# A post-norm decoder layer on one core: the residuals of two attentions added by identity matmuls in PSUM

**Trace summary.** One profiled execution on the slowest core, in us unless ns is written; L12 is line 12 of the kernel. 1 busy time (PEld: TensorE's weight loads), 2 busy tenths in 40 slices (PEclk: granted clock), 3 DMA queues, 4 the chain that ended last, 5 costly groups with the idle time before them and its releaser, 6 DMA issues.

```text
span 282.6 us, 7100 instructions
## 1 busy us (share of the span) xinstructions
PE 231.9 (82%) x2283; PEld 176.4 (62%) x2283; DVE 220.3 (78%) x616; ACT 190.7 (67%) x420; POOL 179.9 (64%) x168
## 2 busy tenths in 40 slices
PE   6988999887889797669857789979989995979940
PEld 3777777675654354234524475669889995968930
DVE  7785999998899999998996469835455672769884
ACT  4597998754899579776664558316667781757863
POOL 7043474543037675489957877777777777677874
PEclk9999999998999979989999799997999996899995
DMA  6694481011500000019914113433434436374564
GB/s 198 231 255 98 83 228 39 2 42 61 161 4 2 0 0 2 5 51 326 337 38 121 48 59 113 133 91 90 124 89 121 115 88 215 94 216 117 175 200 139
DMA packets 38597, 31.89 MB, mean 113 GB/s; under 512 B 12864, under 2 KB 31552, under 8 KB 38432
## 3 DMA queue, kind: packets, MB, share of 16 engines
q1 hardware_dynamic: 34608, 23.90, 29.8%
q0 software_dynamic: 3520, 7.27, 7.5%
q10 hardware_dynamic: 432, 0.27, 0.3%
HBM read 19.95 MB, written 11.47 MB: 111 GB/s over the span
## 4 chain that ended last, share of the span: by engine, by line
DVE 32%; PE 27%; issue 12%; POOL 11%; DMA 8%; ACT 5%; SPq 3%; DVEq 0%; POOLq 0%
POOL x_srt L1968 7%; PE psum L986 6%; PE psum L995 5%; DMA k_heads<-x_srt 4%; DVE prob_sums L1497 4%; DVE maxes L1491 4%; PE psum L569 2%; DMA y_tok<-k_heads,y_rows 2%; DVE prob_sums L1411 2%; PE psum L978 2%; ACT v_blocks L1143 2%; PE psum L586 2%; PE psum L620 2%; DVE turned_room L1422 1%; DVE maxes L1406 1%
## 5 line engine op out<-in xcount | busy, mean ns | idle before, releaser
L2029 POOL DMA_INDIRECT y_tok<-k_heads,y_rows x62 | 61.9, 998 | 19.6 <-issue 13.3
L1314 ACT ACTIVATE k_heads<-psum,k_heads 128x128 f32<-128x128 f32 x124 | 38.7, 363 | 32.4 <-PE psum L986 26.2
L1968 POOL DMA_INDIRECT x_srt<-v_blocks,slot x48 | 47.5, 989 | 17.4 <-issue 17.1
L986 PE MATMUL psum<-k_heads 128*128 128x128 f32 x248 | 41.1, 291 | 2.9 <-DVE k_heads L1824 2.7
L1945 POOL TENSOR_TENSOR k_heads<-k_heads,inv_sums 128x1024 f32<-128x1024 f32 x14 | 27.0, 1938 | 25.0 <-DVE inv_sums L1504 24.9
L995 PE MATMUL psum<-k_heads 128*128 128x128 f32 x248 | 39.6, 284 | 0.3 <-ACT k_heads L1314 0.3
L1824 DVE COPY k_heads<-psum 128x128 f32<-128x128 f32 x62 | 17.7, 287 | 27.8 <-PE psum L978 27.1
L986 PEld LDWEIGHTS psum<-k_heads 128*128 128x128 f32 x248 | 34.7, 203 | 4.6 <-DVE k_heads L1824 4.2
L1933 POOL TENSOR_TENSOR probs<-probs,inv_sums 128x512 f32<-128x512 f32 x16 | 16.7, 1048 | 28.5 <-DVE inv_sums L1416 28.3
L995 PEld LDWEIGHTS psum<-k_heads 128*128 128x128 f32 x248 | 34.6, 202 | 0.5 <-ACT k_heads L1314 0.5
L1808 DVE COPY k_heads<-expert_w 128x514 f32 x62 | 27.8, 454 | 3.8 <-issue 2.9
(11 more groups left out here) (191 smaller groups left out, 522.0 us busy)
## 6 DMA issues: line engine op xcount, KB each, us to landing
expert_w<-e_w SPq DMA_DIRECT2D x1, 4369.0 KB, 16.2
k_heads<-x_srt SPq DMA_DIRECT2D x62, 65.0 KB, 2.2
q_heads<-y_tok SPq DMA_DIRECT2D x8, 256.0 KB, 3.6
x_srt<-pad SPq DMA_DIRECT2D x16, 65.0 KB
xT<-x_t SPq DMA_DIRECT2D x4, 256.0 KB, 4.8
ctxT_k<-ctx_k SPq DMA_DIRECT2D x2, 512.0 KB, 5.7
v_scr<-v_rows SPq DMA_DIRECT2D x4, 256.0 KB, 2.8
ctxT_v<-ctx_v SPq DMA_DIRECT2D x2, 512.0 KB, 5.2
```

What stands on the lines that cost most here:

```text
L986: mm = pe.matmul(bank[2 + t % 2][:, P * a:P * a + P], tile_weights(t)[:, P * a:P * a + P], x_tileT[:, t % 2, :], start=True, stop=True)
L1314: ins = act.activation(h_tile[:, t % 2, a, :], bank[2 + t % 2][:, P * a:P * a + P], ACT.Gelu, bias=tile_weights(t)[:, EW - 2 + a:EW - 1 + a])
L1968: pool.indirect_dma_start(out=x_srt, out_offset=bass.IndirectOffsetOnAxis(ap=slot[:, n:n + 1], axis=0), in_=payloads[:, g, k, :], in_offse ...
L2029: pool.indirect_dma_start(out=y_tok, out_offset=bass.IndirectOffsetOnAxis(ap=y_rows[:, t:t + 1].bitcast(mybir.dt.uint32), axis=0), in_=y_t ...
```

**Timings so far.**

| what | value |
|---|---|
| time, median of 3 (lowest to highest) | 284.67 us (284.65 to 284.94) |
| the profiled execution's own time | 284.4 us |
| its span in the profile | 282.6 us |
| PE matmuls busy | 231.9 us (82%) |
| DVE busy | 220.3 us (78%) |
| ACT busy | 190.7 us (67%) |
| POOL busy | 179.9 us (64%) |
| chain that ended last | DVE 32%, PE 27%, issue 12%, POOL 11%, DMA 8%, ACT 5% |

**Task.**

```python
# x, ctx: (32, 64, 128); 16 heads of 8; all f32
x = layernorm(x + attn(x))               # softmax over 32 positions of axis 0, then out @ W_o.T + b_o
x = layernorm(x + xattn(x, ctx, ctx))    # softmax over the heads (axis=1), then out @ Wo + bo
x = layernorm(x + ffn(x))                # shared expert + top 3 of 15 routed experts (weighted) + x
# layernorm(x) = (x - mean) / sqrt(var + 1e-5), over the last axis of 128
```

**Patch.** PE lays the residual of a chunk into the bank by one matmul of the rows with the identity (128x512, f32), and the output projections of the chunk accumulate onto it. The two additions of DVE (one per chunk in each attention) are gone. DVE's statistics and applications in the first norm, DVE's statistics and ACT's applications in the second read the bank. As the bank is now read until the application ends, the transposes of chunks 0 to 2 wait for all four applications, those of the last chunk use bank 0 instead of 7, and the second attention's bank comes free after ACT's application. The four `x_laid` steps are placed in PE's list ahead of the first projection of their chunk. The waits of POOL's roots count two or three steps of DVE instead of three or four.

```diff
--- before.py
+++ after.py
@@ -349,7 +349,7 @@
         SCALE1 = float(D) ** -0.5
         SCALE2 = float(E) ** -0.5
         CTX_EARLY = 5
-        LAST_BANK = (7, 1, 2, 3)
+        LAST_BANK = (0, 1, 2, 3)
         NORM_V = 14
         CHAIN_BANK = (5, 4, 5, 4)
         RELOAD_LAG = 9
@@ -588,15 +588,20 @@
                                        start=True, stop=True)
                 mm.then_inc(s_head_psum, 1)
 
+            def x_laid(c):
+                if c == 0:
+                    pe.wait_ge(s_v_rows, NC)
+                if c >= 2:
+                    pe.wait_ge(s_x1T, c - 1)
+                pe.wait_ge(s_x_biased, c + 1)
+                pe.matmul(bank[6 + c % 2][:, :], ident, x_rows[:, 4 * c:4 * c + 4, :].rearrange("p g e -> p (g e)"),
+                          start=True, stop=False, skip_group_check=True)
+
             def out_proj(g):
                 c, j = g // 4, g % 4
                 pe.wait_ge(s_head_out, g + 1)
-                if g == 0:
-                    pe.wait_ge(s_v_rows, NC)
-                if j == 0 and c >= 2:
-                    pe.wait_ge(s_x1T, c - 1)
                 pe.matmul(bank[6 + c % 2][:, E * j:E * j + E], head_out[:, g % 2, :], weights[:, W_O:W_O + E],
-                          start=True, stop=True).then_inc(s_attn_proj, 1)
+                          start=False, stop=True, skip_group_check=True).then_inc(s_attn_proj, 1)
 
             def proj_ctx(i):
                 o, h = i // 2, i % 2
@@ -624,8 +629,9 @@
                 if c == NC - 1:
                     pe.wait_ge(s_k_heads, NC)
                     pe.wait_ge(s_exps, NG)
+                    pe.wait_ge(s_ctx_row, CTX_EARLY - 1)
                 for j in range(4):
-                    pe.wait_ge(s_x1, 4 * c + j + 1)
+                    pe.wait_ge(s_x1, 4 * c + (j + 1 if c == NC - 1 else 4))
                     bk = bank[LAST_BANK[j] if c == NC - 1 else 6 + c % 2]
                     mm = pe.transpose(bk[:, P * j:P * j + P], x1_pre[:, c % 2, j, :], ident)
                     if j == 3 or c == NC - 1:
@@ -710,10 +716,13 @@
                 mm.then_inc(s_o_turned, 1)
 
             def out_proj2(c):
-                bk = chain_bank(c, (s_ln2, 4 * c + 1))
+                bk = chain_bank(c, (s_x2, 4 * c + 4))
+                pe.wait_ge(s_x1_biased, c + 1)
+                pe.matmul(bk, ident, x1[:, 4 * c:4 * c + 4, :].rearrange("p g e -> p (g e)"),
+                          start=True, stop=False, skip_group_check=True)
                 for j in range(4):
                     mm = pe.matmul(bk[:, E * j:E * j + E], o_rowsT[:, c % 2, P * j:P * j + P], weights[:, X_O:X_O + E],
-                                   start=True, stop=True)
+                                   start=False, stop=True, skip_group_check=True)
                 mm.then_inc(s_cross_proj, 1)
 
             def x2_turned(c):
@@ -816,6 +825,7 @@
             subtract_max(5)
             proj_k(2)
             weighted(2)
+            x_laid(0)
             out_proj(0)
             scores(7)
             proj_ctx(2)
@@ -836,6 +846,7 @@
             subtract_max(9)
             proj_k(3)
             subtract_max(10)
+            x_laid(1)
             out_proj(4)
             weighted(6)
             scores(11)
@@ -855,6 +866,7 @@
             weighted(10)
             scores(15)
             subtract_max(14)
+            x_laid(2)
             out_proj(8)
             out_proj(9)
             weighted(11)
@@ -865,6 +877,7 @@
             out_proj(11)
             weighted(13)
             weighted(14)
+            x_laid(3)
             out_proj(12)
             out_proj(13)
             weighted(15)
@@ -1140,7 +1153,7 @@
             def x2_apply(c):
                 act.wait_ge(s_nmean2, c + 1)
                 for j in range(4):
-                    act.activation(x2[:, 4 * c + j, :], x2_pre[:, c % 2, j, :], ACT.Identity, bias=nmean2[:, c % 2, j:j + 1],
+                    act.activation(x2[:, 4 * c + j, :], bank[CHAIN_BANK[c]][:, E * j:E * j + E], ACT.Identity, bias=nmean2[:, c % 2, j:j + 1],
                                    scale=rstd2[:, c % 2, j:j + 1]).then_inc(s_x2, 1)
 
             def exp_logits(c):
@@ -1421,30 +1434,25 @@
                     dve.wait_ge(s_head_psum, g - 1)
                 dve.transpose(probs_turned[:, g % 2, :], probs[:, g % 3, :]).then_inc(s_probs_turned, 1)
 
-            def ln1_added(c):
+            def ln1_stats(c):
                 dve.wait_ge(s_attn_proj, 4 * c + 4)
-                dve.wait_ge(s_x_biased, c + 1)
                 if c >= 2:
                     dve.wait_ge(s_x1, 4 * (c - 1))
-                    dve.wait_ge(s_x1_stored[c % 2], 16 * (c // 2))
-                    dve.wait_ge(s_x1_turned, c - 1)
-                dve.tensor_tensor(x1_pre[:, c % 2, :, :].rearrange("p g e -> p (g e)"), bank[6 + c % 2][:, :],
-                                  x_rows[:, 4 * c:4 * c + 4, :].rearrange("p g e -> p (g e)"), ALU.add).then_inc(s_ln1, 1)
-
-            def ln1_stats(c):
-                dve.wait_ge(s_ln1, 3 * (c + 1) - 2)
                 for j in range(4):
-                    ins = dve.bn_stats(bn1[:, c % 2, j, :], x1_pre[:, c % 2, j, :])
+                    ins = dve.bn_stats(bn1[:, c % 2, j, :], bank[6 + c % 2][:, E * j:E * j + E])
                 ins.then_inc(s_ln1, 1)
-                dve.wait_ge(s_ln1, 3 * (c + 1) - 1)
+                dve.wait_ge(s_ln1, 2 * (c + 1) - 1)
                 for j in range(4):
                     ins = dve.bn_aggr(mean_var1[:, c % 2, j, :], bn1[:, c % 2, j, :])
                 ins.then_inc(s_ln1, 1)
 
             def ln1_apply(c):
                 dve.wait_ge(s_rstd1, 2 * (c + 1))
+                if c >= 2:
+                    dve.wait_ge(s_x1_stored[c % 2], 16 * (c // 2))
+                    dve.wait_ge(s_x1_turned, c - 1)
                 for j in range(4):
-                    dve.tensor_scalar(x1_pre[:, c % 2, j, :], x1_pre[:, c % 2, j, :], mean_var1[:, c % 2, j, 0:1],
+                    dve.tensor_scalar(x1_pre[:, c % 2, j, :], bank[6 + c % 2][:, E * j:E * j + E], mean_var1[:, c % 2, j, 0:1],
                                       rstd1[:, c % 2, j:j + 1], ALU.subtract, ALU.mult).then_inc(s_x1, 1)
 
             def q_out(o):
@@ -1511,20 +1519,16 @@
 
             def ln2_stats(c):
                 dve.wait_ge(s_cross_proj, c + 1)
-                dve.wait_ge(s_x1_biased, c + 1)
                 if c >= 2:
                     dve.wait_ge(s_x2, 4 * (c - 1))
-                dve.tensor_tensor(x2_pre[:, c % 2, :, :].rearrange("p g e -> p (g e)"), bank[CHAIN_BANK[c]],
-                                  x1[:, 4 * c:4 * c + 4, :].rearrange("p g e -> p (g e)"), ALU.add).then_inc(s_ln2, 1)
-                dve.wait_ge(s_ln2, 4 * c + 1)
                 for j in range(4):
-                    ins = dve.bn_stats(bn2[:, c % 2, j, :], x2_pre[:, c % 2, j, :])
+                    ins = dve.bn_stats(bn2[:, c % 2, j, :], bank[CHAIN_BANK[c]][:, E * j:E * j + E])
                 ins.then_inc(s_ln2, 1)
-                dve.wait_ge(s_ln2, 4 * c + 2)
+                dve.wait_ge(s_ln2, 3 * c + 1)
                 for j in range(4):
                     ins = dve.bn_aggr(mean_var2[:, c % 2, j, 0:2], bn2[:, c % 2, j, :])
                 ins.then_inc(s_ln2, 1)
-                dve.wait_ge(s_ln2, 4 * c + 3)
+                dve.wait_ge(s_ln2, 3 * c + 2)
                 dve.tensor_reduce(rstd2[:, c % 2, :], mean_var2[:, c % 2, :, 1:3], AX_X, ALU.add).then_inc(s_ln2, 1)
 
             def ln2_mean(c):
@@ -1638,7 +1642,6 @@
             row_max(8)
             turn(5)
             ctx_turned(3)
-            ln1_added(0)
             turn(6)
             ln1_stats(0)
             row_max(9)
@@ -1653,7 +1656,6 @@
             row_sum(10)
             row_sum(11)
             row_max(12)
-            ln1_added(1)
             row_max(13)
             ln1_stats(1)
             turn(10)
@@ -1668,10 +1670,8 @@
             turn(13)
             row_sum(15)
             turn(14)
-            ln1_added(2)
             turn(15)
             ln1_stats(2)
-            ln1_added(3)
             ln1_stats(3)
             ln1_apply(2)
             ctx_out(4)
@@ -1935,7 +1935,7 @@
                                    inv_sums[:, g % 2, :].unsqueeze(2).broadcast_to([P, 16, S]), ALU.mult).then_inc(s_probs, 1)
 
             def rsqrt1(c):
-                pool.wait_ge(s_ln1, 3 * (c + 1))
+                pool.wait_ge(s_ln1, 2 * (c + 1))
                 pool.tensor_scalar(rstd1[:, c % 2, :], mean_var1[:, c % 2, :, 1], EPS, None, ALU.add).then_inc(s_rstd1, 1)
                 pool.wait_ge(s_rstd1, 2 * (c + 1) - 1)
                 pool.tensor_tensor(rstd1[:, c % 2, :], rstd1[:, c % 2, :], minus_half[:, :], ALU.pow).then_inc(s_rstd1, 1)
@@ -1952,7 +1952,7 @@
                                    bias_rows[:, R_XO:R_XO + E].unsqueeze(1).broadcast_to([P, 4, E]), ALU.add).then_inc(s_x1_biased, 1)
 
             def rsqrt2(c):
-                pool.wait_ge(s_ln2, 4 * (c + 1))
```

(1 more changed line is left out.)

**Outcome.** New time over old: 1.0102, so slower.

The change makes the kernel slower: 287.19 us, median of 42 executions, beside 285.25 us, median of 42, for the kernel before in the same comparison; the medians are 1.94 us apart. Of those executions of each kernel that lie within 1.5% of its fastest one, the ratio is 1.0102, 95% interval 1.0076 to 1.0129, which is 2.9 us (2.2 to 3.7). Single executions of either kernel are spread over 6 us and more (before 280.35 to 290.59, after 283.52 to 289.78), so what follows reads stages of the traces rather than ends. The profiled execution of the kernel after took 290.03 us, a late one; that of the kernel before took 284.4 us.

The account below looks back on a forecast made before the run. DVE and PE gate each other until about 69 us, then a chain of waits runs through PE, ScalarE, GpSimd and DVE. First attention about 0, second +0.7, giving 285.2 us, range 283.3 to 286.6.

Parts of the forecast that it names:

- 0.7 for the second: Second attention: +0.5 at chunk 0, 0 at chunk 1, -0.3 at chunk 2, +0.5 at chunk 3, sum +0.7 us.
- the first attention adds up to about 0: First attention: -2.5 us for DVE, +1.7 for two layings, about 0.7 for PSUM reads and waiting transposes, together about 0.
- -2.5 us for the additions: First attention, DVE: removed additions gain 0.6 us at each of chunks 0 to 2 and 0.69 at chunk 3.
- +1.7 for two layings: First attention, PE: layings of chunks 0 and 3 stand in stretches DVE soon waits for, +0.86 us each.
- PE's idle time taking in the other two: First attention: PE has idle time for the other two layings, such as 0.73 us at 61.5 us.
- +0.7 for reads of PSUM: First attention: about 0.7 us for statistics and applications now reading PSUM and transposes waiting for a whole chunk.
- Gates in both directions: Until about 69 us, DVE and PE were both taken as nearly gap-free, each gating the other.
- forecast -0.3: Second attention, chunk 2: saves at most 0.3 us, as PE is idle for little there.
- forecast +0.5, for chunk 3: Second attention, chunk 3: projection ends 0.4 us ahead of the transposes; 0.86 more delays them by about 0.5.
- The term of chunk 0: Second attention: projection at 99.5 us lies on the chain; PE moves by 0.86, DVE gets back part: +0.5 us.
- chunk 1 gives nothing: Second attention: DVE waits 0.66 us for GpSimd's root anyway, so the saved 0.6 becomes a longer wait: 0.

**Why the prediction was wrong.**

**The main cause.** The four identity matmuls of the first attention cost DVE 2.64 us, and the four additions that they replace had cost it 1.61: with the four matmuls left out, and no addition made, DVE reaches the last statistics of the first norm 1.61 us earlier than in the kernel before, with them 1.03 us later, and with each made twice another 3.50 us later, which is all of 4 x 0.86. Reading PSUM in the last two applications adds another 0.5, and DVE's next wait for PE 0.1. DVE thus starts the second attention 1.65 us late, and with the change in the first attention alone 1.80 us; in the second attention this is not given back. The measured loss is 2.9 us (ratio 1.0102, 1.0076 to 1.0129), or 1.94 us between the medians. So, as far as the traces go, the first attention accounts for the larger part of it; how the rest divides is open.

**Direction right, size wrong.** The forecast was 285.2 us against 284.67, a loss of about half a microsecond, with a sum of 0 for the first attention and 0.7 for the second. The measured loss is several times that.

**The step that failed: the first attention adds up to about 0.** It was put together as -2.5 us for the additions, +1.7 for two layings, with PE's idle time taking in the other two, and +0.7 for reads of PSUM. Measured, it adds up to +1.65, and two terms are off by 0.9 each:
- The layings cost 2.64 us, not 1.7. Against the trace of before, DVE's steps slip by 0.79, 0.46, 0.59 and 0.79 us at the four. The two of chunks 1 and 2 were thought hidden in PE's idle time and are hidden by less than half. That idle time was there and was used: PE's waits for DVE from 33 us to the end of this attention fell from 2.2 us to 0.53. But it lies behind other matmuls in PE's list. The laying of chunk 1 stands ahead of the scores, and DVE now waits 0.27 us for them before it can give PE the maximum that PE used to wait for; the laying of chunk 2 stands ahead of work for ACT, whose exponential DVE then awaits for 0.47 us. At the end of the attention PE still waits 0.53 us for DVE (0.73 before) and only then starts the laying of chunk 3.
- The additions gave 1.61 us, not 2.5; some 0.1 of the difference is in the first two applications out of PSUM. The addition of chunk 2 gave nothing: DVE now waits 0.59 us for POOL's normalisation in its place, with or without the layings.
- The reads of PSUM were sized about right: with the additions kept on DVE but written into the bank, and no laying, the second attention starts 0.80 us late.

**Not tested: another place for the layings.** Each laying was tried at one place in PE's list. The one of chunk 3 stands right behind the 0.53 us wait, and no run moved it ahead of it. So the loss is shown for this order of steps; a better one might lose less.

**Gates in both directions.** Both engines were called nearly gap-free and gating one another, which the traces bear out for DVE (0.6 us of waiting in this part) more than for PE; the sum then credited one side in full and charged the other by half. Where each waits for the other in turn, work taken off one saved only up to the next wait for a third party, and work put on the other counted, in full or in part, once it stood ahead of something that the first one needed.

**The second attention is not settled.** Stage by stage, one trace each, the change costs +0.24 us up to the first norm step of chunk 0 against one trace of the kernel before and +0.55 against the other (forecast +0.5), -0.07 from there to chunk 2 (forecast -0.3) and +0.31 from there to the last logits (forecast +0.5, for chunk 3) against the trace of before whose low-clock stretches fall alike. That is 0.5 to 0.8 us beside a forecast of 0.7. It is weak support. The stretch of 15.45 us in which the +0.31 lies took 15.45 us with no laying at all, and 14.11 with each made twice, so what the clock does there outweighs it. The ends say more than the stages: with the change in the second attention alone the ratio is 1.0099 (1.0039 to 1.0158), 1.1 to 4.5 us, while the medians are 0.66 us apart. The term of chunk 0 also depends on the clock, which the forecast left out: it was charged at 0.86 us with part of it given back; at the full clock the change saves 0.69 us there, and at 1.2 GHz the laying takes 1.86 us and the balance turns. That chunk 1 gives nothing because POOL's root is waited for held: from the norm step of chunk 0 to that of chunk 1 DVE takes 24.52 us with the change and 24.59 without, and its wait for the root is 0.76 us where it was 0.66.

**The sum that the traces give** is 1.65 + 0.24 - 0.07 + 0.31 = 2.1 us, or 2.4 with +0.55 for the second term. That lies between the 1.94 us of the medians and the 2.9 us of the ratio (2.2 to 3.7). It ends at the last logits. Behind them nothing was changed, yet the traced execution of the kernel after takes 117.6 us to its end and those of the kernel before 116.7 and 115.0; why is open. Fewer stretches at the full clock do not show as a reason: the mean granted clock over the executions is 0.951 for the kernel after and 0.947 for the kernel before in a comparison of 16.

**What explains only a part.** Slower reading from PSUM alone, with the additions kept on DVE and no laying, makes DVE 0.80 us late at the start of the second attention, half of the 1.65. Its end is not told apart from either kernel: a ratio of 1.0055 (0.9987 to 1.0123), which is -0.4 to 3.5 us. ACT's application out of PSUM is even faster, 1.51 us for four tiles against 1.65. By the Trainium skill, VectorE: DVE Perf Modes, section "Why PSUM operands drop a tier", an f32 operand in PSUM holds DVE to its basic rate. By the Trainium skill, VectorE: DVE Perf Modes, section "The perf-mode tier table (the rule you actually need)", tensor_scalar between f32 tiles in SBUF may run at twice that. The trace agrees in direction, with 1.34 us for four tiles against 1.08. By the Trainium skill, VectorE: DVE Perf Modes, section "The TRN2 errata — SBUF-src ops pay a fixed extra latency per instruction", ScalarE's fixed cost is 224 cycles out of SBUF and 172 out of PSUM; an estimate from these figures at the page's 1.2 GHz is 4 x 52 / 1.2 = 173 ns less for four tiles, and the trace has 140.

**What to carry to other kernels.**

When two engines hand work back and forth, do not set added work against the receiving engine's idle time as a sum. Look at what stands between the place of the new work and the gap: here PE's waits for DVE fell by 1.7 us, and still 2.64 of the 3.44 us of added work reached DVE, because DVE needed matmuls that stood behind it. Credit the removed time only up to the next wait, for whichever engine. Here an addition of 0.6 us on DVE was traded for a 0.86 us f32 matmul on PE on a path through both; the trade won only where PE ran its matmul while DVE had other work, as for one chunk at the full clock (0.69 us saved). To test such a claim, make the suspected work twice and read the slip at one step of the trace (3.50 us for four copies), where ends that are spread over 6 us decide little.

**What the runs showed of the hardware that was not expected.**

- **The granted clock moves the stages behind the first attention by 1 to 2 us without any change of the program.** The kernel before, traced twice, took 13.38 and 15.14 us for the same stretch of work. In the slower of the two, and in the kernel after, a granted clock of about 0.5 began within 2 us of a wait of PE for DVE of 2.01 and 2.48 us, and lay on the shared expert's matmuls; one pair of instructions that takes 1.98 us at the full clock took 3.32. In the other trace there was the same wait (2.48 us) and no low stretch behind it. The Trainium skill, TensorE: Matmul & The Clock Gate, section "What's actually happening", ties the 1.2 GHz state to how busy PE has recently been, on a count that does not start with the kernel. The two traces of the same program agree in that the low stretches fall at different places: 156.5 to 160 us in one, 148 to 152 in the other.
- **An f32 matmul of 512 columns sets off the next after 0.86 us** at the full clock and after 1.86 us for the one that ran at 1.2 GHz.
- **tensor_scalar of DVE on 128x128 f32 tiles is slower out of PSUM (1.34 us for four) than out of SBUF (1.08), bn_stats hardly (0.89 against 0.87)**, and ACT's activation is faster (1.51 against 1.65).
